# k-v sums in bursts of four, one mixing matrix, and four slots of x ahead of the parameters

**Profiler page.** One profiled execution on the slowest core, in us unless ns is written; L12 is line 12 of the kernel. 1 busy time (PEld: TensorE's weight loads), 2 busy tenths in 40 slices (PEclk: granted clock), 3 DMA queues, 4 the chain that ended last, 5 costly groups with the idle time before them and its releaser, 6 DMA issues.

```text
span 2299.5 us, 62671 instructions
## 1 busy us (share of the span) xinstructions
PE 2221.1 (97%) x25964; PEld 1088.0 (47%) x25964; DVE 1666.0 (72%) x2251; ACT 1635.5 (71%) x2594; POOL 1435.3 (62%) x2069
## 2 busy tenths in 40 slices
PE   2888899999999999999999999999999999999999
PEld 1444454445444454444544445444544445444444
DVE  7899987776777767777787767777687776666620
ACT  1677777777777777777777777777777777777755
POOL 1688866666666666666666666666666666666610
PEclk9999999999999999999999999999999999999999
DMA  9233256654666546665566646666466653333335
GB/s 330 65 91 97 68 168 204 201 188 146 196 201 197 178 155 196 202 203 161 170 199 207 196 146 184 200 205 194 143 193 198 199 183 116 125 129 127 109 138 197
DMA packets 206524, 391.34 MB, mean 170 GB/s; under 512 B 20640, under 2 KB 21920, under 8 KB 206240
## 3 DMA queue, kind: packets, MB, share of 16 engines
q1 hardware_dynamic: 203520, 385.95, 53.1%
q10 hardware_dynamic: 2720, 1.38, 0.3%
HBM read 253.04 MB, written 134.22 MB: 168 GB/s over the span
## 4 chain that ended last, share of the span: by engine, by line
PE 86%; DVE 7%; ACT 3%; DMA 1%; issue 1%; POOL 1%; ACTq 0%; SPq 0%; POOLq 0%; DVEq 0%
PE prod L683 18%; PE prod L685 16%; PE prod L684 16%; PE blend L716 9%; PE blend L718 9%; PE blend L717 9%; PE acc L699 8%; DVE sigma L580 2%; DVE kv L572 2%; ACT sq L424 2%; DMA ring<-in_x 1%; DVE stats L522 1%; DMA out<-o_sb 0%; PE small L731 0%; PE blend L757 0%
## 5 line engine op out<-in xcount | busy, mean ns | idle before, releaser
L572 DVE TENSOR_TENSOR kv<-prod,bias 128x960 f32<-128x960 f32 x512 | 592.1, 1157 | 353.7 <-PE prod L685 353.4
L424 ACT ACTIVATE sq<-kv 128x960 f32<-128x960 f32 x512 | 515.0, 1006 | 434.7 <-DVE kv L572 427.4
L683 PE MATMUL prod<-w_hi,ring 128*128 128x480 f16 x2048 | 755.0, 369 | 0.2 <-POOL ring L338 0.2
L685 PE MATMUL prod<-w_hi,ring 128*128 128x480 f16 x2048 | 749.6, 366 | 0.0
L684 PE MATMUL prod<-w_lo,ring 128*128 128x480 f16 x2048 | 749.5, 366 | 0.0
L580 DVE TENSOR_REDUCE sigma<-sq 128x64 f32<-128x960 f32 x512 | 588.7, 1150 | 158.7 <-ACT sq L424 153.0
L354 POOL TENSOR_TENSOR kv<-kv,inv_kv 128x512 f32<-128x512 f32 x512 | 542.0, 1059 | 66.7 <-DVE inv_kv L586 39.3
L343 POOL TENSOR_TENSOR kv<-sigma,eps_h 128x64 f32<-128x64 f32 x512 | 166.5, 325 | 604.5 <-ACT sigma L430 604.5
L338 POOL TENSOR_TENSOR ring<-xa,ring 128x512 f16<-128x512 f32 x448 | 518.8, 1158 | 0.0
L439 ACT ACTIVATE o_sb<-blend,shift,out_scale 128x512 f32<-128x512 f32 x512 | 389.8, 762 | 39.0 <-PE blend L718 35.5
L716 PE MATMUL blend<-ring,m_hi 128*128 128x512 f16 x1024 | 388.1, 379 | 1.2 <-ACT o_sb L439 1.2
(11 more groups left out here) (107 smaller groups left out, 1060.5 us busy)
## 6 DMA issues: line engine op xcount, KB each, us to landing
out<-o_sb SPq DMA_DIRECT2D x512, 256.0 KB, 3.3
xs<-in_x SPq DMA_DIRECT2D x448, 256.0 KB, 3.2
xa<-in_x SPq DMA_DIRECT2D x224, 512.0 KB, 4.4
ring<-in_x SPq DMA_DIRECT2D x16, 1024.0 KB, 18.1
ring<-in_L_conv_w_qkv ACTq DMA_DIRECT2D x1, 768.0 KB, 8.8
ring<-in_tables ACTq DMA_DIRECT2D x1, 190.0 KB, 5.9
tab<-in_tables ACTq DMA_DIRECT2D x1, 128.0 KB, 3.4
ring<-in_L_conv_vln_w ACTq DMA_DIRECT2D x1, 128.0 KB, 8.1
```

The source lines that it names most:

```text
L424: nc.scalar.activation(sq[:, :].rearrange("p (t h j) -> p t h j", t=GT, j=J), kv[:, s % KVS, :, :, 0:J], ACT.Square).then_inc(squared, 1)
L572: dve.tensor_tensor(kv[:, s % KVS, :, :, 0:J], prod[:, 2 * (s % 2):2 * (s % 2) + 2, 0:KV].rearrange("p t (h j) -> p t h j", j=J), bias[:, ...
L683: pe.matmul(o, hi, w_hi[:, a, :], start=a == 0, stop=False)
L685: ins = pe.matmul(o, lo, w_hi[:, a, :], start=False, stop=a == HALVES - 1)
```

**Starting point.**

| | before |
|---|---|
| median of 3 runs | 2301.4 us (2300.28 to 2301.63) |
| the profiled execution, its span | 2301.28 us, 2299.5 us |
| TensorE matmul busy | 2221.1 us, 97% |
| VectorE, ScalarE, GpSimd busy | 72%, 71%, 62% |
| chain that ended last: TensorE, VectorE, ScalarE | 86%, 7%, 3% |
| `accumulate` (L699) on that chain | 8% |
| granted clock of TensorE | 1.00 |

**Reference program.**

```python
def reference(x, w_qkv, b_qkv, kln_w, kln_b, vln_w, vln_b):
    y = _gn(x)                                   # 32 groups, per image
    qkv = jnp.einsum('bchw,oc->bhwo', y, w_qkv) + b_qkv
    q, k, v = jnp.split(qkv.reshape(b, n, HEADS, -1), 3, axis=-1)
    k = _layernorm(k, kln_w, kln_b)              # std with ddof=1
    v = _layernorm(v, vln_w, vln_b)
    kv = jnp.einsum('bnhd,bnhe->bhde', k, v) / n
    out = jnp.einsum('bnhd,bhde->bnhe', q, kv)
    return x + out.reshape(b, h, w, c).transpose(0, 3, 1, 2)
```

**Patch.** From step 60 on, `accumulate` runs for four steps in a row, after the projection of a step, in place of once in each step; the first 60 steps keep single calls. For that `kv` has five slots in place of three. One mixing matrix is kept in place of two; its diagonal is added by VectorE in `split_m` and no longer by two matmuls, and the shift is multiplied one step earlier, into a free part of `acc`. The buffers `xs` and `o_sb` have two slots each in place of three, chunks of x are asked for one step later, and in the last image the two slots of `xs` serve as further output slots. At the start, four slots of x in place of one are loaded ahead of the wait for the parameters, and seven in place of nine have their statistics taken ahead of the work on the parameters.

```diff
-ACC = 3
+ACC = 2
+BATCH = 4
+SINGLY = ISTEPS - BATCH
-KVS = 3
+KVS = 5
+SIGS = 3
-XSS = 3
-OUTS = 3
+XSS = 2
+OUTS = 2
+LAST_OUTS = STEPS - ISTEPS
...
+        def out_place(k):
+            if k < LAST_OUTS:
+                return k % OUTS, k // OUTS
+            i = (k - LAST_OUTS) % (OUTS + XSS)
+            return i, (k - LAST_OUTS) // (OUTS + XSS) + (LAST_OUTS // OUTS if i < OUTS else 0)
+
+        def out_at(k):
+            i = out_place(k)[0]
+            return o_sb[:, i, :] if i < OUTS else xs[:, i - OUTS, :]
+
+        def batches(n):
+            return n if n <= SINGLY else SINGLY + (n - SINGLY + BATCH - 1) // BATCH
...
             for i in range(N // SLOT):
-                if i == 1:
+                if i == 4:
                     sp.wait_ge(consts_in, 16 * 10)
...
-                b, j = (s + 2) // ISTEPS, (s + 2) % ISTEPS
+                b, j = (s + 1) // ISTEPS, (s + 1) % ISTEPS
...
-            first_stats(range(0, 9))
+            first_stats(range(0, 7))
...
             def add_bias(s):
                 if s >= KVS:
-                    dve.wait_ge(kv_done, s - KVS + 1)
+                    dve.wait_ge(kv_done, batches(s - KVS + 1))
...
             def split_m(b):
                 dve.wait_ge(m_prod, b + 1)
-                hi = m_hi[:, b % 2, :, :, :].rearrange("p g a c -> p (g a c)")
-                lo = m_lo[:, b % 2, :, :, :].rearrange("p g a c -> p (g a c)")
+                for g in range(2):
+                    part = small[:, g * (C + P):g * (C + P) + P]
+                    own(dve.scalar_tensor_tensor(part, ident[:, :], d_row[:, g:g + 1], part, ALU.mult, ALU.add))
+                if b >= 1:
+                    dve.wait_ge(mixed, ISTEPS * b)
+                hi = m_hi[:, :, :, :].rearrange("p g a c -> p (g a c)")
+                lo = m_lo[:, :, :, :].rearrange("p g a c -> p (g a c)")
...
-            def accumulate(s):
-                pe.wait_ge(v_scaled, s + 1)
+            def accumulate(first, count):
+
+                pe.wait_ge(v_scaled, first + count)
...
+                for s in range(first, first + count):
+                    i = s % KVS
...
                 ins.then_inc(kv_done, 1)
...
-                if ACC <= s < STEPS + ACC:
-                    accumulate(s - ACC)
+                if ACC < s <= SINGLY + ACC:
+                    accumulate(s - ACC - 1, 1)
                 if s < STEPS:
                     project(s, 0)
                 if 1 <= b <= B and j == 2:
                     multiply_u(b - 1)
                 if s < STEPS:
                     project(s, 1)
+                if SINGLY + ACC < s < STEPS + ACC and (s - ACC) % BATCH == BATCH - 1:
+                    accumulate(s - ACC - BATCH + 1, BATCH)
```

More of the change, by code:

```diff
@@ L83, in build @@
         sq = sb("sq", [P, GT * KV], fp32)
-        sigma = sb("sigma", [P, KVS, GT, 2 * HEADS], fp32)
-        sig_kv = sb("sig_kv", [P, KVS, GT, HEADS], fp32)
-        inv_kv = sb("inv_kv", [P, KVS, GT, HEADS], fp32)
+        sigma = sb("sigma", [P, SIGS, GT, 2 * HEADS], fp32)
+        sig_kv = sb("sig_kv", [P, SIGS, GT, HEADS], fp32)
         w_hi = sb("w_hi", [P, HALVES, KV], fp16)
@@ L95, in build @@
         l_sc = sb("l_sc", [P, 2, P], fp32)
-        d_mat = sb("d_mat", [P, 2, P], fp32)
         s_mat = sb("s_mat", [P, 2, P], fp32)
         u_mat = sb("u_mat", [P, 2, C + 1], fp32)
-        m_hi = sb("m_hi", [P, 2, 2, HALVES, P], fp16)
-        m_lo = sb("m_lo", [P, 2, 2, HALVES, P], fp16)
+        m_hi = sb("m_hi", [P, 2, HALVES, P], fp16)
+        m_lo = sb("m_lo", [P, 2, HALVES, P], fp16)
         stats = sb("stats", [P, HALVES, N // UNIT, 6], fp32)
@@ L185, in build @@
         xs_in = [sem(f"xs_in{i}") for i in range(XSS)]
-        stored = [sem(f"stored{i}") for i in range(OUTS)]
+        stored = [sem(f"stored{i}") for i in range(OUTS + XSS)]
         stats_done = sem("stats_done")
@@ L272, in store @@
                 sp.wait_ge(evacuated, k + 1)
-                sp.dma_start(out_v[b, :, half, u * UNIT:(u + 1) * UNIT], o_sb[:, k % OUTS, :])\
-                  .then_inc(stored[k % OUTS], 16)
+                sp.dma_start(out_v[b, :, half, u * UNIT:(u + 1) * UNIT], out_at(k))\
+                  .then_inc(stored[out_place(k)[0]], 16)
             for c in range(XSS):
@@ L288, in _ @@
                     store(s - SHIFT)
-            for i in range(OUTS):
-                sp.wait_ge(stored[i], 16 * len(range(i, STEPS, OUTS)))
+            for k in range(STEPS - OUTS - XSS, STEPS):
+                i, before = out_place(k)
+                sp.wait_ge(stored[i], 16 * (before + 1))
         @block.gpsimd
@@ L342, in sigmas @@
                 i = s % KVS
-                nc.gpsimd.tensor_tensor(kv[:, i, :, :, J], sigma[:, i, :, :],
+                nc.gpsimd.tensor_tensor(kv[:, i, :, :, J], sigma[:, s % SIGS, :, :],
                                         eps_h[:, None, :].to_broadcast([P, GT, 2 * HEADS]),
@@ L346, in sigmas @@
                 pool.wait_ge(pool_sig, s + 1)
-                nc.gpsimd.tensor_tensor(sig_kv[:, i, :, :], kv[:, i, :, 0:HEADS, J],
+                nc.gpsimd.tensor_tensor(sig_kv[:, s % SIGS, :, :], kv[:, i, :, 0:HEADS, J],
                                         kv[:, i, :, HEADS:, J], ALU.mult).then_inc(sig_kv_ready, 1)
@@ L353, in scale_v @@
                 v = kv[:, i, :, HEADS:, :]
-                nc.gpsimd.tensor_tensor(v, v, inv_kv[:, i, :, :, None].to_broadcast([P, GT, HEADS, D]),
+                nc.gpsimd.tensor_tensor(v, v, sig_kv[:, s % SIGS, :, :, None].to_broadcast([P, GT, HEADS, D]),
                                         ALU.mult).then_inc(v_scaled, 1)
@@ L428, in roots @@
                 act.wait_ge(summed, s + 1)
-                t = sigma[:, s % KVS, :, :]
+                t = sigma[:, s % SIGS, :, :]
                 nc.scalar.activation(t, t, ACT.Sqrt, scale=1.0 / (D - 1)).then_inc(sigma_ready, 1)
@@ L435, in evacuate @@
                     act.wait_ge(shift_ready, b + 1)
-                if k >= OUTS:
-                    act.wait_ge(stored[k % OUTS], 16 * (k // OUTS))
+                if k == LAST_OUTS:
+                    act.wait_ge(stats_done, 2 * IUNITS * B)
+                i, before = out_place(k)
+                if before:
+                    act.wait_ge(stored[i], 16 * before)
                 act.wait_ge(mixed, k + 1)
-                nc.scalar.activation(o_sb[:, k % OUTS, :], blend[:, half, :], ACT.Identity,
+                nc.scalar.activation(out_at(k), blend[:, half, :], ACT.Identity,
                                      scale=out_scale[:, b % 2, half:half + 1],
@@ L563, in fold @@
                 dve.tensor_tensor(l_sc[:, :, :], l_mat[:, :, :],
-                                  small[:, 0:2 * P].rearrange("p (g c) -> p g c", g=2), ALU.mult)
-                dve.tensor_scalar(d_mat[:, 0, :], ident[:, :], d_row[:, 0:1], None, ALU.mult)
-                dve.tensor_scalar(d_mat[:, 1, :], ident[:, :], d_row[:, 1:2], None, ALU.mult).then_inc(folded, 1)
+                                  small[:, 0:2 * P].rearrange("p (g c) -> p g c", g=2), ALU.mult).then_inc(folded, 1)
             def add_bias(s):
                 if s >= KVS:
-                    dve.wait_ge(kv_done, s - KVS + 1)
+                    dve.wait_ge(kv_done, batches(s - KVS + 1))
                 dve.wait_ge(projected, s + 1)
@@ L579, in sum_squares @@
                 dve.wait_ge(squared, s + 1)
-                dve.tensor_reduce(sigma[:, s % KVS, :, :],
+                dve.tensor_reduce(sigma[:, s % SIGS, :, :],
                                   sq[:, :].rearrange("p (t h j) -> p t h j", t=GT, j=J),
@@ L585, in invert @@
                 dve.wait_ge(sig_kv_ready, s + 1)
-                dve.reciprocal(inv_kv[:, s % KVS, :, :], sig_kv[:, s % KVS, :, :]).then_inc(inv_ready, 1)
+                dve.reciprocal(sig_kv[:, s % SIGS, :, :], sig_kv[:, s % SIGS, :, :]).then_inc(inv_ready, 1)
             def read_sums(b):
-                dve.wait_ge(kv_done, ISTEPS * (b + 1))
+                dve.wait_ge(kv_done, batches(ISTEPS * (b + 1)))
                 dve.tensor_tensor(s_mat[:, :, :], acc[:, 0:2 * P].rearrange("p (g c) -> p g c", g=2),
@@ L602, in out_shift @@
                 dve.wait_ge(shift_prod, b + 1)
-                own(dve.tensor_tensor(shift[:, i, :], small[:, 0:HALVES], total[:, i, :], ALU.mult))
+                own(dve.tensor_tensor(shift[:, i, :], acc[:, 2 * P + 2:2 * P + 4], total[:, i, :], ALU.mult))
                 dve.tensor_tensor(shift[:, i, :], shift[:, i, :], gmean[:, i, :], ALU.add).then_inc(shift_ready, 1)
-            first_stats(range(9, N // SLOT))
+            first_stats(range(7, N // SLOT))
             for a in range(HALVES):
@@ L622, in _ @@
                     read_sums(b - 1)
+                if j == 3 and b >= 1:
+                    split_m(b - 1)
                 if b + 1 < B:
@@ L638, in _ @@
                 if j == 2 and b >= 1:
-                    split_m(b - 1)
-                if j == 3 and b >= 1:
                     out_shift(b - 1)
```

(38 more changed lines are left out.)

**Forecast.** The prediction took TensorE to bound the kernel where mix and projection run together. From 2301.4 us it took 37 for the bursts and 5 for the start, giving about 2260 us, 8 times in 10 between 2228 and 2286.

**Outcome.**

| | before | after |
|---|---|---|
| median | 2301.52 us (2300.28 to 2303.51, 4 runs) | 2246.47 us (2246.28 to 2248.3, 4 runs) |
| profiled execution, its span | 2301.28 us, 2299.5 us | 2246.39 us, 2244.7 us |

What follows compares the result with a forecast made beforehand.

Steps and rivals of the forecast that it cites:

- The price of a change: Between large and small matmuls on TensorE: 0.11 us for each dropped change, an estimate from bounds, 37 us over 113 bursts.
- both bounds that the prediction named: Dropped changes on TensorE, steps 60 to 511: 28 us at the 0.08 us gap alone, 57 if the way back costs as much.
- The prediction's rival: Bursts wait for scaled v: 0.6 us at each of 113, 68 us, time about 2327 us; chance of slower 0.09.
- Its other half: At the bias addition: each burst also holds up the next one, part of the rival's 0.6 us wait per burst.
- The diagonal: Diagonal added by VectorE: lies off the path while VectorE and ScalarE have idle time; no time counted.
- The start: VectorE's 8.42 us wait for the second slot of x mostly goes; parameters share DMA engines, so 5 us gained.
- the term for the bursts: Steps 60 to 511 on TensorE: 113 bursts each drop three changes at 0.11 us, 37 us gained.

**Why the prediction came out on the right side, and which of its terms were wrong.**

**The main cause: fewer changes between large and small matmuls on a TensorE without gaps.** The time fell by 55 us because TensorE, which bounds the kernel from the first mix to the last projection (443 steps), pays for each change from the 128-wide fp16 matmuls to the 32-wide fp32 ones and back, and the bursts of four drop three changes of four. With each step's sums in a call of their own again (only the first three steps of an image stay together), and all else of the change kept, the kernel took 2298.3 us, 0.9981 of before, and four steps took 16.88 us as before; with bursts of two 2265.9 us and 16.50; with bursts of four 2246.5 and 16.23. The bursts of two stand at the same place of the step as those of four, so between these two it is the number of calls that counts: 0.27 us for a call dropped. From single calls to bursts of two the place changed too, and a call dropped gave 0.19 us; no gain by the place shows.

**The price of a change was forecast at half its size.** The prediction took 0.11 us for each dropped change, from the 0.08 us gap that shows ahead of the first small matmul and a guess for the way back, and so 37 us. Four undisturbed steps gained 0.65 us, 0.216 for each dropped change, and 443 / 4 x 0.65 is 72 us, above both bounds that the prediction named, 28 and 57. The way back was the larger half: before, the last of the 32 small matmuls begins at 1003.81 (1003.54 + 0.46, less the 0.2 of one matmul) and the next projection at 1003.93, with 0.12 us between them where small matmuls follow each other in 0.01. The weight loads show it from the other side (timeline of TensorE's weight loads before, at the sums of one step):

```profile
1002.80 0.10 PEld L717 LDWEIGHTS blend<-ring,m_hi 128*128 128x128 f16 x1
1003.02 0.10 PEld L718 LDWEIGHTS blend<-ring,m_lo 128*128 128x128 f16 x1
1003.54 0.35 PEld L699 LDWEIGHTS acc<-kv 128*32 128x32 f32 x32 [0.42 <-issue]
1003.93 0.10 PEld L683 LDWEIGHTS prod<-w_hi,ring 128*128 128x128 f16 x1
1003.95 0.10 PEld L684 LDWEIGHTS prod<-w_lo,ring 128*128 128x128 f16 x1
```

Between large matmuls a weight load begins about 0.2 us ahead of its matmul (1003.02 for the matmul of 1003.24). At both changes it begins with its matmul, at 1003.54 and at 1003.93, and the lead is lost; whether the lost lead is the cause of the gap, or goes with it, no run shows.

The two kinds of matmul differ in tile width and in type, and it is the width that costs. At each image boundary the kernel before goes from the mix to fp32 matmuls of the same width, which make the mixing matrix, and from these to the sums (timeline of TensorE; an fp32 matmul of the source stands as two in the trace):

```profile
1118.63 0.38 PE L718 MATMUL blend<-ring,m_lo 128*128 128x512 f16 x1
1118.85 0.38 PE L743 MATMUL small<-l_sc,u_mat 128*128 128x128 f32 x2
1119.07 0.39 PE L745 MATMUL small<-d_mat,ident 128*128 128x128 f32 x2
1119.29 0.83 PE L743 MATMUL small<-l_sc,u_mat 128*128 128x128 f32 x6
1119.96 0.39 PE L745 MATMUL small<-d_mat,ident 128*128 128x128 f32 x2
1120.28 0.46 PE L699 MATMUL acc<-kv 128*32 128x32 f32 x32
```

From fp16 to fp32 at one width the next matmul begins 0.22 us after the last mix, as between two matmuls of the mix, so the change of type costs nothing. From 128 to 32 columns within fp32 it begins 0.32 us after a pair that takes 0.22 (1119.07 to 1119.29): the gap of 0.1 us is back.

The Trainium skill, "TensorEngine Tiling (Array Packing)", section Tiling Modes, says that changing the tiling mode, and not just the tile, drains TensorE; by that rule each call pays once on the way in and once on the way out, and the trace agrees, with 0.2 us for both. "TensorE: Matmul & The Clock Gate" of the Trainium skill, section Step-by-step: what each phase is for, has weight loads pulled ahead of matmuls in flight where the row groups don't conflict or the load goes to a background weight buffer; the trace agrees for the large matmuls and shows no such lead at the two changes.

**Part of it was given back where the faster steps ran into scaled v.** The 443 steps would take 443 / 4 x 16.23 = 1798 us undisturbed and took 1831.6, 34 us more; before the same sum is 1869.5 and 1891.1, 22 us more. So of the 72 us 60 were left. The prediction's rival, that every burst waits 0.6 us for scaled v, did not come: the waits of TensorE that show from 330 to 2140 us were these, 15 for scaled v where there are over 100 bursts (us in total, times, longest); steps with a burst took 11 us in all above their median, 0.1 each, and 6.6 of the 11 in the sixth step of the images alone.

```profile
PE acc L727 <- POOL kv L374: 8.0, 15, 1.0
PE prod L710 <- issue: 1.2, 3, 0.6
PE prod L711 <- issue: 1.2, 2, 1.0
```

Its other half was true: the bias addition was held up by a burst 110 times, 151 us in all, but VectorE had that time to spare: its idle time ahead of the bias addition was 290.9 us over the whole kernel, before 353.7 (waits of the same stretch):

```profile
DVE kv L593 <- PE acc L727: 151.2, 110, 1.5
```

**The diagonal was not off the path.** The prediction held that VectorE's additions of the diagonal cost nothing. They stand ahead of the sum of squares of a step whose scaled v the burst of the image's sixth step waits for (the additions, that sum and the scaled v in the timeline of after; the squares were there from 1368.81 on, and the split of the mixing matrix stands between):

```profile
1367.96 0.66 DVE L618 SCALAR_TENSOR_TENSOR small<-ident,d_row,small 128x128 f32<-128x128 f32 x2
1370.59 1.13 DVE L601 TENSOR_REDUCE sigma<-sq 128x64 f32<-128x960 f32 x1
1373.87 1.05 POOL L374 TENSOR_TENSOR kv<-kv,sig_kv 128x512 f32<-128x512 f32 x1
```

The burst begins at 1374.97, after 0.95 us of waiting. Without the additions (the output then lacks that part of x) it waited 0.28 us, and the kernel took 2242.7 us in its one run. The two matmuls that TensorE no longer does make up for it in part: they are the two pairs on L745 above, some 0.22 us each, 0.45 us of each image against 0.7.

**The start was forecast with the wrong sign.** The prediction counted 5 us gained by four slots of x ahead of the parameters; the first projection came 3.9 us later. VectorE's wait for the second slot (8.42 us) only moved to later slots, and the parameters, which shared the DMA engines with the slots, were late: the largest load landed 16.6 us after its issue, before 8.8 (DMA issues, KB each, us to landing, of after and then of before).

```profile
ring<-in_L_conv_w_qkv ACTq DMA_DIRECT2D x1, 768.0 KB, 16.6
```

```profile
ring<-in_L_conv_w_qkv ACTq DMA_DIRECT2D x1, 768.0 KB, 8.8
```

With only seven slots of statistics to do ahead, VectorE then stood 4.12 us idle; with nine again the first projection began at 69.83 us in place of 72.80. So 3 us of the loss come from moving two slots of statistics behind a wait that the same change made longer. With nine slots 1 us of it stays, and no gain: VectorE's statistics end as before, and 24 matmuls whose result nobody reads, and which stand ahead of the group mean on TensorE, begin at 58.27 us, before at 57.01, both released by GpSimd's part of the weights. Of the 3.9 us, 2.55 are late statistics (their group mean on TensorE begins at 66.41 us, before at 63.86); the rest is TensorE's clock, which fell after TensorE had waited for them: the 16 matmuls that stand ahead of the first projection took 5.08 us, not the 3.40 of before.

**The end was not forecast.** From the last projection to the last image's first mix it took 16.99 us, before 13.61: the last burst holds four steps and waits for the scaled v of the last of them, 3.53 us, while single calls had all but one set done by then, and the clock fell in that wait too. With nine slots of statistics at the start the wait was the same and the clock did not fall; the stretch then took 15.84 us, so the clock cost some 1.1 us of it. Single calls took 14.43 us: 0.8 us do not come from the burst, and there as in the kernel after the last image's first mix waits 1.58 us for VectorE's split of the mixing matrix, before not at all. Against it the last image's mixes took 1.5 us less, by four output slots in place of three (argued from the traces; not tried by itself), and the first image's projections 2.8 us less, of which 1.4 stayed with single calls; neither was tried further. Together the forecast of 2260 us missed by 13.5 us, because the term for the bursts, 37 us, was too small by more than the start, the waits at image boundaries and the end took back. That it came so near is in part luck: the bursts were undervalued by 35 us, and some 21 us that were not foreseen went the other way.

**What to carry to other kernels.**

Where TensorE runs without gaps, count the changes between matmuls of different tile width, not only the matmuls: here each dropped pair of changes, there and back, was worth 0.22 us, eight tenths of the 0.27 us that a whole set of 32 small matmuls takes, and some more buffers bought them. Read both sides of a change in the trace, the gap ahead and the one behind, before pricing it. A load moved ahead of others makes the others late: here three more slots of x ahead of the parameters gained nothing, and with less work left to fill the wait for the parameters they lost 3 us more. Look at what the engine has left to do when its data is late.

**What the runs showed of the hardware.**

The small matmuls are fast once they run: 128 of 128x32 fp32 weights and 32 columns, over four column strips, begin within 1.10 us (the 1.30 us of a burst less the 0.20 that one takes), 8.7 ns apart. So a set of 32 costs less than 0.3 us, and over 40% of the 0.47 us that a single call took was the change.

TensorE's clock fell twice within the kernel after, each time behind a stretch in which TensorE waited, and what came next paid. The profile of after by stretches (stretch, its length, busy time and instructions of PE, PEld, DVE, ACT and POOL, then the granted clock as a share of 2.4 GHz, DMA share and GB/s), first at the start, then at the end:

```profile
64.00:68.00 4.00, 1.31 (x8) 0.74 (x7) 2.96 (x7) 0.00 (x0) 0.00 (x0) 1.00 0.00 0
68.00:72.80 4.80, 4.80 (x18) 1.91 (x16) 0.87 (x3) 4.26 (x8) 2.27 (x2) 0.64 0.00 0
```

```profile
2143.00:2147.00 4.00, 1.09 (x6) 0.29 (x3) 1.53 (x3) 2.39 (x4) 2.16 (x4) 1.00 0.22 84
2147.00:2150.50 3.50, 2.88 (x131) 2.24 (x132) 0.42 (x1) 0.00 (x0) 0.56 (x1) 0.52 0.16 58
```

In both places TensorE had done little (1.31 of 4.00 us, 1.09 of 4.00) before the clock fell to its lower level, 1.2 GHz, for part of the next stretch. The last burst fell into the lower clock and took 1.94 us in place of 1.30:

```profile
2147.62 1.94 PE L727 MATMUL acc<-kv 128*32 128x32 f32 x128 [3.53 <-POOL kv L374]
```

Such a wait did not always lower it: with nine slots of statistics at the start, the last burst waited as long behind a stretch as empty (1.14 of 4.00 us), the clock stayed at 1.00, and the burst took its 1.30 us.

```profile
2140.90:2144.90 4.00, 1.14 (x6) 0.29 (x3) 1.58 (x3) 2.44 (x4) 2.11 (x4) 1.00 0.21 78
```

```profile
2145.57 1.30 PE L727 MATMUL acc<-kv 128*32 128x32 f32 x128 [3.54 <-POOL kv L374]
```
